# A graph network kernel of seventeen phases: block ends without GpSimd's drain, semaphores cleared by ranges

## The chip, the cores and the metric

The kernel runs on one core of a Trainium2 chip. The core has five engines with instruction queues of their own: TensorE (PE, matrix products; PEld loads its weights), VectorE (DVE), ScalarE (ACT), GpSimd (POOL) and SyncE (SP, which here starts transfers). A q behind an engine's name in a row (POOLq, SPq) marks instructions that its queue alone executes: branches, waits, semaphore operations, starts of transfers. The metric is the time of one execution on the device in microseconds (us); less is better.

## The reference

A graph of 50000 nodes with 128 features each and 25000 edges, sorted by target. Four layers stand one behind another, and behind each a layer norm of input plus output. Cut to what matters:

```python
edge_index = jnp.stack([src, dst])
x = _layernorm(x + _L0(x, edge_index))          # graph convolution: x @ W, weighted sum over edges, batch norm, relu
x = _layernorm(x + _L1(x, edge_index))          # capsule routing: 8 capsules of 16, 4 iterations of
                                                #   scores = <h_dst[row], h_src[col]>, softmax over a row, sum, normalise
x = _layernorm(x + _L2(x, edge_index, edge_attr_128))
                                                # attention over edges (8 heads), messages summed at src, @ Wo,
                                                #   layer norm, 128 -> 512 relu -> 128
x = _layernorm(x + _L3(x, src, dst))            # mean over neighbours, @ W.T, layer norm
```

Gathers (`x[src]`) and sums over edges (`segment_sum`) go through indirect transfers between device memory and the core's memory; everything else is dense work on tiles of 128 partitions.

## The kernel before

`build` calls seventeen phases in a row: constants, ids, order by target, count, rank and sum, moments, order by source, wide order, split of biases, capsules, routing, scores, softmax, message sum, transformer (the feed-forward part), segment sum, mean layer. A phase writes its tensors to device memory, and the next one reads them. Within a phase the engines run side by side over 200 groups of 128 edges or 49 groups of 1024 nodes, and are held together by the phase's semaphores.

Each phase is one block: `with nc.Block() as block:` with a function per engine (`@block.sync`, `@block.vector`, ...). Each engine's instructions stand in the order in which its function issues them; there is no scheduler. The rows name the block's `with` line at its end, so L364 is the end of rank and sum, L1423 of moments, L1639 of capsules, L2035 of routing, L2916 of the transformer phase, L234 of count, L923 of segment sum, L3244 of the mean layer.

At a block's end stands a barrier of the five engines. In the built program it reads so: TensorE, VectorE, ScalarE and SyncE each execute one DRAIN, which waits until the release semaphore is 0 and then adds 1 to the gather semaphore, and one EVENT_SEMAPHORE, which waits for the release. GpSimd executes a DRAIN without any semaphore, then an EVENT_SEMAPHORE that waits until the gather semaphore is 4, and one that sets the release. Then every engine branches into the next block.

Behind each phase's block `clear_semaphores` opens a second one, in which GpSimd alone has work: it sets the semaphores of the phase to zero, since the next phases use the same numbers again. So there are 34 blocks and 34 such barriers. Line 74 is the clear, line 70 the end of the clearing block.

Where GpSimd has scattered rows, its function ends with waits for the last of these transfers. This is the end of it in `rank_and_sum_phase`; moments, capsules, routing, transformer and segment sum end alike:

```python
                pipeline(EG, (gather, 0), (scatter, 3))
                for g in range(EG - US, EG):
                    pool.wait_ge(k.scattered[g % US], stored(g))
```

GpSimd's other work is to generate the descriptors of indirect gathers and scatters (the DMA_INDIRECT rows). In count it issues only sixteen gathers and is then at the block's end; in scores and in the message sum it also runs ahead of the others.

Of the kernel before, what the change touches and what calls it, by code (L numbers as in the profile page):

```python
# [66 lines left out]

def clear_semaphores(nc, sems):

    with nc.Block() as block:  # L70
        @block.gpsimd
        def _(pool):
            for s in sems:
                pool.sem_clear(s)


def fill(k, eng, table, rows, filled):
# [5 lines left out]
def ids_phase(k):  # L83

    nc = k.nc
    with ExitStack() as st:
# [10 lines left out]
        step = k.sem(st, "ids_step")  # L97
        turned = k.sem(st, "ids_turned")
        stored = k.sem(st, "ids_stored")
        with nc.Block() as block:  # L100
            @block.sync
            def _(sp):
                sp.wait_ge(padded, 1)
# [51 lines left out]
def constants_phase(k):  # L155

    nc = k.nc
    with ExitStack() as st:
        it = k.sb(st, "cst_iota", [P, P], I32)
        ih = k.sb(st, "cst_iota_high", [P, NCOL], I32)  # L160
        ip = k.sb(st, "cst_iota_part", [P, 1], I32)
        made = k.sem(st, "cst_made")
        step = k.sem(st, "cst_step")
        with nc.Block() as block:
            @block.gpsimd
            def _(pool):
                nc.gpsimd.iota(it[:, :], pattern=[[1, P]], base=0, channel_multiplier=0).then_inc(made, 1)
                nc.gpsimd.iota(ih[:, :], pattern=[[1, NCOL]], base=0, channel_multiplier=0).then_inc(made, 1)
                nc.gpsimd.iota(ip[:, :], pattern=[[0, 1]], base=0, channel_multiplier=1).then_inc(made, 1)

            @block.vector
            def _(dve):
                nc.vector.memset(k.ones[:, :], 1.0).then_inc(step, 1)
                nc.vector.memset(k.ones_bias[:, :], 1.0)
                nc.vector.memset(k.zeros[:, :], 0.0).then_inc(step, 1)
                nc.vector.memset(k.eps[:, :], EPS).then_inc(step, 1)
                dve.wait_ge(made, 3)

                nc.vector.tensor_copy(k.iota_row16[:, :], it[:, :])
                nc.vector.tensor_copy(k.iota_high16[:, :], ih[:, :])  # L180
                nc.vector.tensor_copy(k.iota_row[:, :], it[:, :]).then_inc(step, 1)
                nc.vector.tensor_copy(k.iota_high[:, :], ih[:, :]).then_inc(step, 1)
                nc.vector.tensor_copy(k.iota_part[:, :], ip[:, :]).then_inc(step, 1)
                dve.wait_ge(step, 6)
                nc.vector.tensor_scalar(k.ident[:, :], k.iota_row[:, :], k.iota_part[:, 0:1], None,
                                        ALU.is_equal).then_inc(step, 1)
                nc.vector.tensor_scalar(k.ident16[:, :], k.iota_row[:, :], k.iota_part[:, 0:1], None, ALU.is_equal)

                nc.vector.tensor_scalar(k.before[:, :], k.iota_row[:, :], k.iota_part[:, 0:1], None,
                                        ALU.is_gt).then_inc(step, 1)  # L190
                nc.vector.tensor_scalar(k.earlier[:, :], k.iota_row[:, :], k.iota_part[:, 0:1], None,
                                        ALU.is_lt).then_inc(step, 1)

                nc.vector.tensor_scalar(k.last_part[:, :], k.iota_part[:, :], float(P - 1), None,
                                        ALU.is_equal).then_inc(step, 1)
                dve.wait_ge(step, 10)
        clear_semaphores(nc, [made, step])


# [13 lines left out]
def count_phase(k, rows):  # L213

    nc = k.nc
    with ExitStack() as st:
# [14 lines left out]
        based = k.sem(st, "cnt_based")  # L231
        filled = k.sem(st, "cnt_filled")
        rooted = k.sem(st, "cnt_rooted")
        with nc.Block() as block:  # L234
            @block.sync
            def _(sp):

# [88 lines left out]
def rank_and_sum_phase(k, order, rows):  # L326

    nc = k.nc
    with ExitStack() as st:
# [21 lines left out]
        s = {x: k.sem(st, "rank_" + x) for x in names}  # L351
# [9 lines left out]
        def stored(g):  # L361
            return out0[g % US] + g // US * 16 * GT + 16 * GT

        with nc.Block() as block:  # L364
            @block.sync
            def _(sp):
                def load_src(g):
# [187 lines left out]
def order_phase(k, order, tag):  # L555
# [3 lines left out]
    nc = k.nc  # L559
    sorted_ = order.payload is not None  # L560
    with ExitStack() as st:
# [5 lines left out]
        same = k.sb(st, tag + "_same", [P, T])  # L567
        pt = k.ps(st, tag + "_pt", [P, 4, 512])
        s = {x: k.sem(st, f"{tag}_{x}") for x in ("loaded", "stored", "step", "turned", "shifted")}
        with nc.Block() as block:  # L570
            @block.sync
            def _(sp):
                if sorted_:
# [151 lines left out]
def message_sum_phase(k, order, table, dest, project, bias, beside, late):  # L725

    nc = k.nc
    with ExitStack() as st:
# [17 lines left out]
        def landed(g):  # L746
            return in0[g % SS] + (g // SS + 1) * 16 * GT

        with nc.Block() as block:
            @block.sync  # L750
            def _(sp):
                def load(g):
# [121 lines left out]
def segment_sum_phase(k, order, table, width, index, dest, tag, weigh, project=None, bias=None,  # L874
# [7 lines left out]
    nc = k.nc  # L882
    with ExitStack() as st:
# [25 lines left out]
        sems = list(s.values())  # L909
# [10 lines left out]
            return {"sync": beside.sync_stages, "vector": beside.vector_stages, "scalar": beside.scalar_stages,  # L920
                    "tensor": beside.tensor_stages}[engine] if beside else ()

        with nc.Block() as block:  # L923
            @block.sync
            def _(sp):
                def load(g):
# [465 lines left out]
def moments_phase(k, ready):  # L1392
# [4 lines left out]
    with ExitStack() as st:  # L1397
# [22 lines left out]
        def nth(n):  # L1420
            return 16 * (n // YS + 1)

        with nc.Block() as block:  # L1423
            @block.sync
            def _(sp):
                def load(n):
# [117 lines left out]
def split_biases(k, st, tag, biases, parts=None):  # L1544
# [7 lines left out]
    with ExitStack() as inner:  # L1552
        step = k.sem(inner, tag + "_step")
        work = k.sb(inner, tag + "_work", [3, 5, D])
        half = k.sb(inner, tag + "_half", [3, 3, D], BF16)
        with nc.Block() as block:
            @block.vector
            def _(dve):
                c = Chain(dve, step, 9 * len(biases) + 1)
                c.begin(0)  # L1560
                for out in parts:
                    ins = v.memset(out[:, :, :], 0.0)
                c.link(ins)
                for rows, w, out in zip(biases, widths, parts):
                    h, r = half[:, :, 0:w], work[:, :, 0:w]
                    c.link(v.tensor_copy(h[:, 0, :], rows))
                    c.link(v.tensor_tensor(r[:, 0, :], rows, h[:, 0, :], ALU.subtract))
                    c.link(v.tensor_copy(h[:, 1, :], r[:, 0, :]))
                    c.link(v.tensor_tensor(r[:, 1, :], r[:, 0, :], h[:, 1, :], ALU.subtract))
                    c.link(v.tensor_copy(h[:, 2, :], r[:, 1, :]))  # L1570
                    c.link(v.tensor_scalar(r[:, 2, :], h[:, 0, :], k.ident[0:3, 0:1], None, ALU.mult))
                    c.link(v.scalar_tensor_tensor(r[:, 3, :], h[:, 1, :], k.ident[0:3, 1:2], r[:, 2, :], ALU.mult,
                                                  ALU.add))
                    c.link(v.scalar_tensor_tensor(r[:, 4, :], h[:, 2, :], k.ident[0:3, 2:3], r[:, 3, :], ALU.mult,
                                                  ALU.add))
                    c.link(v.tensor_copy(out[0:3, :, :], r[:, 4, :].unsqueeze(1).broadcast_to([3, 4, w])))
                c.end()
        clear_semaphores(nc, [step])
# [25 lines left out]
def capsules_phase(k, wide):  # L1604
# [3 lines left out]
    with ExitStack() as st:  # L1608
# [27 lines left out]
        def nth(n):  # L1636
            return 16 * (n // CS + 1)

        with nc.Block() as block:  # L1639
            @block.sync  # L1640
            def _(sp):
                def load(n):
# [208 lines left out]
def wide_order_phase(k, wide):  # L1851
# [4 lines left out]
    with ExitStack() as st:  # L1856
# [13 lines left out]
        pe_ends = [k.ps(st, f"wo_ends_ps{a}", [P, 512]) for a in range(2)]  # L1870
        pe_t = k.ps(st, "wo_t_ps", [P, 2, 2, P])
        s = {x: k.sem(st, "wo_" + x) for x in ("loaded", "step", "rows", "turned", "picked", "ends_turned")}
        with nc.Block() as block:
            @block.sync
            def _(sp):
                for rows, first in ((row4, 0), (next4, 1)):
# [89 lines left out]
def routing_phase(k, wide, steps):  # L1966
# [7 lines left out]
    with ExitStack() as st:  # L1974
# [57 lines left out]
            return 32 * (step * (RU + 1) + sum(len(end_pieces(m)) for m in range(n)))  # L2032
        assert sum(len(end_pieces(n)) for n in range(RU)) == RU + 1

        with nc.Block() as block:  # L2035
            @block.sync
            def _(sp):
                def put_ends(step):
# [336 lines left out]
def scores_phase(k, o, ends):  # L2375
# [4 lines left out]
    with ExitStack() as st:  # L2380
# [24 lines left out]
        def run(*stages):  # L2405
            pipeline(EG, *((lambda g, f=f: f(g, g // 2, g % 2, P), lag) for f, lag in stages))

        with nc.Block() as block:
            @block.sync
            def _(sp):  # L2410
                edge_attr = k.a["edge_attr_128"]
# [248 lines left out]
def softmax_phase(k, ends):  # L2660

    nc = k.nc
    with ExitStack() as st:
# [15 lines left out]
                                               "exp", "shifted", "probs", "back", "unpacked", "put")}  # L2679
        keep, gate, edge, far, row, row_far = ends.keep, ends.gate, ends.edge, ends.far, ends.row, ends.row_far  # L2680
        tiles = k.scores[:, 0:CW * CT, :].rearrange("p (c k) h -> p k h c", c=CW)
        with nc.Block() as block:
            @block.sync
            def _(sp):
                for kt in range(CT):
# [187 lines left out]
def transformer_phase(k, by_src, late):  # L2873
# [7 lines left out]
    with ExitStack() as st:  # L2881
# [31 lines left out]
        def nth(n):  # L2913
            return n // TL * 16 + 16

        with nc.Block() as block:  # L2916
            @block.sync
            def _(sp):
                def load(n):
# [304 lines left out]
def mean_layer_phase(k, own_part, out):  # L3224
# [4 lines left out]
    with ExitStack() as st:  # L3229
# [11 lines left out]
        def nth(n):  # L3241
            return n // ML * 16 + 16

        with nc.Block() as block:  # L3244
            @block.sync
            def _(sp):
                def load(tile, table, what, free):
# [221 lines left out]
```

## Time and profile before

| | us |
|---|---|
| median of 3 runs | 5469.89 (5460.76 to 5470.37) |
| the profiled execution | 5465.91 |
| its span, first to last instruction | 5464.1 |
| busy TensorE / VectorE / ScalarE / GpSimd | 3402.5 / 3850.1 / 2300.0 / 2922.7 |
| mean granted TensorE clock | 0.812 of full speed |

The clock is in shares of 2.4 GHz; 0.50 is the lower of its two levels, 1.2 GHz. Busy times leave out what only the queues execute, barriers and clears among them. The profiled execution lies within the range of the others.

### The profile page before, as it was taken

To read this page: it belongs to the slowest core of one execution; us is meant where nothing else is said; L and a number is where in the kernel's file an instruction comes from. 1 tells how busy PE (TensorE), PEld (TensorE's weight loads), DVE (VectorE), ACT (ScalarE), POOL (GpSimd) and SP (SyncE) were. 2 spreads that over 40 slices of the span, in tenths; PEclk is the share of its full clock that TensorE was granted. 3 is DMA by queue.
4 is the path that set the end of the run, shared out by engine and by line. 5 is a ranking of instruction groups with operands and counts; after the bars stand their busy time and mean duration, and the time that the engine had idled before them with its cause. 6 is when DMAs were issued, how large, how long until landed. Compare 5 with 4: busy or idle time off the path is not lost. (4 is left out here: it accounts for less than half of the span.)

```text
span 5464.1 us, 70158 instructions
## 1 busy us (share of the span) xinstructions
PE 3402.5 (62%) x19808; PEld 2653.6 (49%) x19808; DVE 3850.1 (70%) x11207; ACT 2300.0 (42%) x5320; POOL 2922.7 (53%) x2733
## 2 busy tenths in 40 slices
PE   5788855187712377643267745556999974774543
PEld 1455545177601255543166633334777754664443
DVE  9977768299835467532377767886899964666997
ACT  0344410099800166532123213444666651325776
POOL 3477767335567433257777727665776555550000
PEclk9999978599955689865588867778999987996666
DMA  5566679199857778732367537883555535775564
GB/s 199 150 188 187 188 246 336 58 284 312 260 162 265 243 253 278 249 119 75 86 210 258 186 57 234 277 263 122 179 189 188 179 138 155 248 242 185 208 212 155
DMA packets 684298, 1095.92 MB, mean 201 GB/s; under 512 B 108828, under 2 KB 451919, under 8 KB 677662
## 3 DMA queue, kind: packets, MB, share of 16 engines
q1 hardware_dynamic: 580712, 908.27, 50.7%
q0 software_dynamic: 103200, 183.16, 11.0%
q8 instruction: 162, 2.65, 0.2%
q14 instruction: 224, 1.84, 0.1%
HBM read 664.33 MB, written 439.19 MB: 202 GB/s over the span
## 5 line engine op out<-in xcount | busy, mean ns | idle before, releaser
L2326 PE MATMUL ro_end<-vals,end_mask 128*2 128x128 f32 x1600 | 247.3, 321 | 381.5 <-DVE vals L2190 282.6
L2452 POOL DMA_INDIRECT sc_rows<-layer,node_idx x400 | 390.5, 976 | 128.9 <-issue 121.6
L2326 PEld LDWEIGHTS ro_end<-vals,end_mask 128*2 128x2 f32 x1600 | 149.8, 97 | 469.9 <-DVE vals L2190 293.9
L3058 ACT ACTIVATE tf_hidden<-tf_h_ps,pre_b 128x512 f32<-128x512 f32 x392 | 268.7, 687 | 227.1 <-PE tf_h_ps L3098 210.7
L2352 PE MATMUL ro_acc<-vals,ro_mask 128*126 128x128 f32 x1600 | 247.8, 320 | 186.6 <-ACT ro_square L2284 139.8
L1685 POOL DMA_INDIRECT cap_own<-layer,w_own x200 | 205.3, 1027 | 287.2 <-SPq L1665 237.7
L3110 PE MATMUL tf_o_ps<-pre_w,tf_hidden 128*128 128x128 f32 (+1 forms) x3136 | 358.0, 275 | 0.0
L3098 PE MATMUL tf_h_ps<-tf_x_t,pre_w 128*128 128x512 f32 x784 | 349.1, 598 | 10.2 <-ACT tf_hidden L3058 9.0
L3110 PEld LDWEIGHTS tf_o_ps<-pre_w,tf_hidden 128*128 128x128 f32 (+1 forms) x3136 | 353.9, 192 | 0.5 <-issue 0.5
L2140 POOL TENSOR_TENSOR vals<-ro_both,ro_weight 126x1024 f32<-126x1024 f32 x75 | 144.9, 1932 | 348.4 <-ACT ro_weight L2308 270.3
L2352 PEld LDWEIGHTS ro_acc<-vals,ro_mask 128*126 128x126 f32 x1600 | 229.3, 229 | 209.2 <-issue 174.1
L1188 PE MATMUL ml_conv_out<-pre_mean_wt,ml_conv_tsb 128*128 128x128 f32 (+1 forms) x784 | 176.4, 416 | 232.6 <-DVEq L3282 229.1
L771 POOL DMA_INDIRECT msg_rows<-values,s_eid x200 | 210.8, 1054 | 188.8 <-POOLq L70 103.6
L967 POOL DMA_INDIRECT agg<-mean_sums,d_last x200 | 209.8, 1049 | 174.8 <-ACT mean_sums L1012 127.1
L852 PE MATMUL msg_acc<-msg_pair,msg_vals 128*128 128x512 f32 (+3 forms) x400 | 170.9, 587 | 192.1 <-DVE msg_pair L644 168.0
L2959 POOL DMA_INDIRECT tf_edge_x<-y,tf_src_idx x200 | 200.8, 1004 | 156.7 <-SPq L2936 98.9
L1188 PEld LDWEIGHTS ml_conv_out<-pre_mean_wt,ml_conv_tsb 128*128 128x128 f32 (+1 forms) x784 | 164.7, 319 | 245.7 <-issue 241.3
L700 POOL DMA_INDIRECT msum<-late_sent,s_last x200 | 214.5, 1073 | 113.4 <-issue 109.2
L208 POOL DMA_INDIRECT x_src<-in_x_dram,node_idx x200 | 231.0, 1155 | 81.6 <-issue 59.0
L1595 POOL DMA_INDIRECT sorted<-payload,rank x200 | 230.1, 1150 | 73.5 <-issue 62.2
L2127 POOL DMA_INDIRECT ro_far<-layer,w_far x200 | 216.3, 1081 | 94.0 <-issue 60.2
L2153 POOL DMA_INDIRECT layer<-ro_far,w_last x200 | 215.0, 1075 | 95.3 <-issue 60.3
(491 smaller groups left out, 10948.6 us busy)
## 6 DMA issues: line engine op xcount, KB each, us to landing
ro_mask<-masks SPq DMA_DIRECT2D x100, 504.0 KB, 4.6
layer<-zeros SPq DMA_DIRECT2D x96, 512.0 KB
si_both<-layer SPq DMA_DIRECT2D x48, 1024.0 KB, 6.1
ro_far<-far SPq DMA_DIRECT2D x75, 512.0 KB, 6.4
ro_both<-both SPq DMA_DIRECT2D x75, 512.0 KB, 6.0
agg<-zeros SPq DMA_DIRECT2D x48, 512.0 KB
mom_x<-in_x_dram SPq DMA_DIRECT2D x48, 512.0 KB, 9.4
mom_agg<-agg SPq DMA_DIRECT2D x48, 512.0 KB, 8.0
```

What stands on the lines that cost most here:

```text
L208: k.nc.gpsimd.indirect_dma_start(out=rows[:, t, :], out_offset=None, in_=k.x, in_offset=bass.IndirectOffsetOnAxis(ap=k.node_idx[:, 0, t:t ...
L700: pool.indirect_dma_start(out=self.dest, out_offset=bass.IndirectOffsetOnAxis(ap=self.order.last_idx[:, t:t + 1], axis=0), in_=self.sent[: ...
L1188: mm = self.k.nc.tensor.matmul(self.out[b][0:p, j, :], self.turned_sb[:, 4 * b + j, 0:p], self.weight, start=plain, stop=plain or j == 3, ...
L1595: k.nc.gpsimd.indirect_dma_start(out=k.sorted4[:, :], out_offset=bass.IndirectOffsetOnAxis(ap=k.rank[:, t:t + 1], axis=0), in_=k.payload[: ...
L2127: nc.gpsimd.indirect_dma_start(out=far[real, u, j, :], out_offset=None, in_=k.layer1_halves, in_offset=bass.IndirectOffsetOnAxis(ap=wide.f ...
L2153: nc.gpsimd.indirect_dma_start(out=k.layer1_halves, out_offset=bass.IndirectOffsetOnAxis(ap=wide.last[real, t:t + 1], axis=0), in_=sent[re ...
L2326: mm = nc.tensor.matmul(end_ps[0:2, j, :], k.end_mask[:, t, :], k.vals[:, t, :], start=True, stop=True, skip_group_check=True)
L2352: mm = nc.tensor.matmul(acc[w][real, j, :], mask[:, u, j, :], k.vals[:, tile(n, j), :], start=True, stop=True, skip_group_check=True)
L2452: nc.gpsimd.indirect_dma_start(out=rows[:, g % SC, c * GT + j, :], out_offset=None, in_=k.layer1, in_offset=bass.IndirectOffsetOnAxis(ap=k ...
L3058: nc.scalar.activation(hidden[:, h, b, :], h_ps[b][:, :], ACT.Relu, bias=b1[:, b:b + 1]).then_inc(s["bent"], 1)
L3098: nc.tensor.matmul(h_ps[b][:, :], w1[:, b * P:(b + 1) * P], x_t[:, u, 4 * h:4 * h + 4, :].rearrange("p j e -> p (j e)"), start=True, stop= ...
L3110: mm = nc.tensor.matmul(o_ps[h][0:p, j, :], hidden[:, h, b, j * P:j * P + p], w2[:, b, :], start=b == 0, stop=b == NB - 1)
```

## The change

All blocks are opened with `no_gpsimd_drain=True`, and the clears go by ranges. The diff has the first of the phase blocks; sixteen more lines change in the same way, and nothing else does. In the program after, every line from the clear on stands four lines lower.

```diff
 def clear_semaphores(nc, sems):
 
-    with nc.Block() as block:
+    numbers = sorted(s.num for s in sems)
+    with nc.Block(no_gpsimd_drain=True) as block:
         @block.gpsimd
         def _(pool):
-            for s in sems:
-                pool.sem_clear(s)
+            first = 0
+            for last in range(len(numbers)):
+                if last + 1 == len(numbers) or numbers[last + 1] != numbers[last] + 1:
+                    pool.sem_clear(range(numbers[first], numbers[last] + 1))
+                    first = last + 1
...
-        with nc.Block() as block:
+        with nc.Block(no_gpsimd_drain=True) as block:
             @block.sync
```

The built program shows what the argument does to a block's end. GpSimd's DRAIN is gone; its two EVENT_SEMAPHOREs stay. The other four engines keep a DRAIN, now without semaphores, and behind it stands a new EVENT_SEMAPHORE, which waits until the release is 0 and adds 1 to the gather semaphore. Over the program that is 34 instructions fewer on GpSimd and 34 more on each of the four others. The clears go from 329 to 29.

GpSimd's instructions at the end of rank and sum, before: the last scatter (L401), the branch out of the block, the clears (ISA), and the first transfers of the moments phase (L1595). Drains and waits of their own are not among the rows of an order.

```order
L401 DMA agg<-rank_sums,d_last 50000x128 [waits rank_copied]
L401 DMA agg<-rank_sums,d_last 50000x128 x3
L364 UNCONDITIONAL_BRANCH [waits scattered1,scattered0,scattered2]
L71 UNCONDITIONAL_BRANCH [waits barrier_Pool_Activation_PE_DVE_SP_gather]
L74 ISA x22
L70 UNCONDITIONAL_BRANCH
L1448 UNCONDITIONAL_BRANCH [waits barrier_Pool_Activation_PE_DVE_SP_gather]
L1595 DMA sorted<-payload,rank 25600x4 x8
```

The same place on GpSimd after:

```order
L405 DMA agg<-rank_sums,d_last 50000x128 [waits rank_copied]
L405 DMA agg<-rank_sums,d_last 50000x128 x3
L368 UNCONDITIONAL_BRANCH [waits scattered1,scattered0,scattered2]
L72 UNCONDITIONAL_BRANCH [waits barrier_Pool_Activation_PE_DVE_SP_gather]
L77 ISA
L71 UNCONDITIONAL_BRANCH
L1452 UNCONDITIONAL_BRANCH [waits barrier_Pool_Activation_PE_DVE_SP_gather]
L1599 DMA sorted<-payload,rank 25600x4 x8
```

22 clears became one; the transfers and their waits are the same.

GpSimd at the end of routing, before, with the first gathers of the scores phase (L2452):

```order
L2153 DMA layer<-ro_far,w_last 100000x128 x7
L2035 UNCONDITIONAL_BRANCH [waits scattered2,scattered1,scattered0]
L71 UNCONDITIONAL_BRANCH [waits barrier_Pool_Activation_PE_DVE_SP_gather]
L74 ISA x43
L70 UNCONDITIONAL_BRANCH
L2444 UNCONDITIONAL_BRANCH [waits barrier_Pool_Activation_PE_DVE_SP_gather]
L2452 DMA sc_rows<-layer,node_idx 128x256 x32
```

The same place on GpSimd after:

```order
L2157 DMA layer<-ro_far,w_last 100000x128 x7
L2039 UNCONDITIONAL_BRANCH [waits scattered2,scattered1,scattered0]
L72 UNCONDITIONAL_BRANCH [waits barrier_Pool_Activation_PE_DVE_SP_gather]
L77 ISA x3
L71 UNCONDITIONAL_BRANCH
L2448 UNCONDITIONAL_BRANCH [waits barrier_Pool_Activation_PE_DVE_SP_gather]
L2456 DMA sc_rows<-layer,node_idx 128x256 x32
```

43 clears became three, since the numbers of this phase's semaphores have two gaps. Scores, message sum, transformer, segment sum and mean layer have three ranges too, the eleven other phases one. On the four other engines nothing moves.

## Rows read from the trace of the kernel before

**Rows 1.** The page: busy us (share of the span) xinstructions of each engine.
```profile
PE 3402.5 (62%) x19808; PEld 2653.6 (49%) x19808; DVE 3850.1 (70%) x11207; ACT 2300.0 (42%) x5320; POOL 2922.7 (53%) x2733
```

**Rows 2.** Windows: us, PE, PEld, DVE, ACT, POOL busy (x), PEclk, DMA share, GB/s.
```profile
723.00:728.00 5.00, 0.00 (x0) 0.00 (x0) 0.00 (x0) 0.00 (x0) 0.00 (x0) 0.50 0.00 0
...
4544.30:4550.60 6.30, 0.00 (x0) 0.00 (x0) 0.00 (x0) 0.00 (x0) 0.00 (x0) 0.50 0.00 0
```

**Rows 3.** Line 364: duration ns min/median/max, first and last start us.
```profile
L364 ACTq DRAIN  x1: 288/288/288, 713.7 to 713.7; - x1
L364 POOLq COMPARE_BRANCH  x1: 43/43/43, 723.1 to 723.1; - x1
L364 POOLq DRAIN  x1: 4633/4633/4633, 723.3 to 723.3; - x1
```

**Rows 4.** Lines 1423, 1639, 2035 and 2916: drains at these blocks' ends.
```profile
L1423 SPq DRAIN  x1: 7/7/7, 972.6 to 972.6; - x1
...
L1423 POOLq DRAIN  x1: 7238/7238/7238, 1026.8 to 1026.8; - x1
...
L1639 POOLq DRAIN  x1: 6349/6349/6349, 1551.8 to 1551.8; - x1
...
L2035 POOLq DRAIN  x1: 2007/2007/2007, 2664.6 to 2664.6; - x1
...
L2916 POOLq DRAIN  x1: 6268/6268/6268, 4544.3 to 4544.3; - x1
```

**Rows 5.** Lines 234 and 923: drains at these blocks' ends.
```profile
L234 POOLq DRAIN  x1: 42884/42884/42884, 31.2 to 31.2; - x1
...
L234 DVEq DRAIN  x1: 17/17/17, 185.5 to 185.5; - x1
...
L923 POOLq DRAIN  x1: 7565/7565/7565, 4928.9 to 4928.9; - x1
...
L923 SPq DRAIN  x1: 7/7/7, 4939.9 to 4939.9; - x1
```

**Rows 6.** Line 74: all clears, then by windows: split, capsules, routing, transformer, mean.
```profile
L74 POOLq EVENT_SEMAPHORE_RANGE_CLEAR  x329: 37/38/47, 4.5 to 5463.8; - x165
...
L74 POOLq EVENT_SEMAPHORE_RANGE_CLEAR  x1: 38/38/38, 1073.6 to 1073.6; - x1
...
L74 POOLq EVENT_SEMAPHORE_RANGE_CLEAR  x41: 37/38/43, 1558.3 to 1561.2; - x41
...
L74 POOLq EVENT_SEMAPHORE_RANGE_CLEAR  x43: 37/38/47, 2666.8 to 2669.5; - x43
...
L74 POOLq EVENT_SEMAPHORE_RANGE_CLEAR  x40: 37/38/43, 4550.8 to 4553.3; - x40
...
L74 POOLq EVENT_SEMAPHORE_RANGE_CLEAR  x32: 37/38/38, 5461.8 to 5463.8; - x32
```

**Rows 7.** Line 70: ends of the clearing blocks; the last row behind the split alone.
```profile
L70 POOLq DRAIN  x17: 34/34/108, 4.7 to 5463.9; - x17
L70 SPq EVENT_SEMAPHORE  x17: 17/17/17, 4.9 to 5464.1; - x17
...
L70 PEldq EVENT_SEMAPHORE  x17: 51/51/51, 4.9 to 5464.1; - x17
...
L70 POOLq EVENT_SEMAPHORE  x2: 17/17/17, 1073.7 to 1073.8; - x2
```

**Rows 8.** Timeline of GpSimd: start us, us, engine line op [idle before <-releaser].
```profile
703.02 1.04 POOL L401 DMA_INDIRECT agg<-rank_sums,d_last  x1 [12.03 <-ACT rank_sums L494]
704.36 0.98 POOL L401 DMA_INDIRECT agg<-rank_sums,d_last  x1 [0.30 <-issue]
...
730.50 0.97 POOL L1595 DMA_INDIRECT sorted<-payload,rank  x1 [8.62 <-POOLq L70]
```

**Rows 9.** Busy time by windows at the start of the transformer phase, columns as above.
```profile
3722.00:3772.00 50.00, 35.47 (x187) 25.76 (x188) 38.00 (x126) 15.53 (x27) 37.69 (x32) 0.77 0.40 138
3772.00:3822.00 50.00, 50.00 (x283) 35.78 (x282) 43.05 (x152) 32.96 (x65) 38.43 (x39) 1.00 0.47 153
```

More of the change, by code:

```diff
@@ L163, in constants_phase @@
         step = k.sem(st, "cst_step")
-        with nc.Block() as block:
+        with nc.Block(no_gpsimd_drain=True) as block:
             @block.gpsimd
@@ L233, in count_phase @@
         rooted = k.sem(st, "cnt_rooted")
-        with nc.Block() as block:
+        with nc.Block(no_gpsimd_drain=True) as block:
             @block.sync
@@ L362, in stored @@
             return out0[g % US] + g // US * 16 * GT + 16 * GT
-        with nc.Block() as block:
+        with nc.Block(no_gpsimd_drain=True) as block:
             @block.sync
@@ L569, in order_phase @@
         s = {x: k.sem(st, f"{tag}_{x}") for x in ("loaded", "stored", "step", "turned", "shifted")}
-        with nc.Block() as block:
+        with nc.Block(no_gpsimd_drain=True) as block:
             @block.sync
@@ L747, in landed @@
             return in0[g % SS] + (g // SS + 1) * 16 * GT
-        with nc.Block() as block:
+        with nc.Block(no_gpsimd_drain=True) as block:
             @block.sync
@@ L921, in also @@
                     "tensor": beside.tensor_stages}[engine] if beside else ()
-        with nc.Block() as block:
+        with nc.Block(no_gpsimd_drain=True) as block:
             @block.sync
@@ L1421, in nth @@
             return 16 * (n // YS + 1)
-        with nc.Block() as block:
+        with nc.Block(no_gpsimd_drain=True) as block:
             @block.sync
@@ L1555, in split_biases @@
         half = k.sb(inner, tag + "_half", [3, 3, D], BF16)
-        with nc.Block() as block:
+        with nc.Block(no_gpsimd_drain=True) as block:
             @block.vector
@@ L1637, in nth @@
             return 16 * (n // CS + 1)
-        with nc.Block() as block:
+        with nc.Block(no_gpsimd_drain=True) as block:
             @block.sync
@@ L1872, in wide_order_phase @@
         s = {x: k.sem(st, "wo_" + x) for x in ("loaded", "step", "rows", "turned", "picked", "ends_turned")}
-        with nc.Block() as block:
+        with nc.Block(no_gpsimd_drain=True) as block:
             @block.sync
@@ L2033, in routing_phase @@
         assert sum(len(end_pieces(n)) for n in range(RU)) == RU + 1
-        with nc.Block() as block:
+        with nc.Block(no_gpsimd_drain=True) as block:
             @block.sync
@@ L2406, in run @@
             pipeline(EG, *((lambda g, f=f: f(g, g // 2, g % 2, P), lag) for f, lag in stages))
-        with nc.Block() as block:
+        with nc.Block(no_gpsimd_drain=True) as block:
             @block.sync
@@ L2681, in softmax_phase @@
         tiles = k.scores[:, 0:CW * CT, :].rearrange("p (c k) h -> p k h c", c=CW)
-        with nc.Block() as block:
+        with nc.Block(no_gpsimd_drain=True) as block:
             @block.sync
@@ L2914, in nth @@
             return n // TL * 16 + 16
-        with nc.Block() as block:
+        with nc.Block(no_gpsimd_drain=True) as block:
             @block.sync
@@ L3242, in nth @@
             return n // ML * 16 + 16
-        with nc.Block() as block:
+        with nc.Block(no_gpsimd_drain=True) as block:
             @block.sync
```

## The prediction

> **What bounds the kernel now.** I read the page first for shares: the busiest engine, VectorE, is at work for 3850.1 us of a span of 5464.1, 70% [rows 1]. The reader is to see that no engine fills the span; the program is seventeen phases one behind another, and the chain of waits that ended last reaches only into the last phase, so it can't price a change made at every seam. So I went on to the seams: the answers for the line of each phase's `with nc.Block()`, which list the DRAIN and EVENT_SEMAPHORE instructions of all five engines at that block's end, then those of the block in `clear_semaphores` (lines 70 and 74), and last the windows and the timeline around them.
>
> A seam costs the whole core. Until the slowest of the five engines has reported, none goes on, so whatever the last engine does there is on the path that sets the end, and what the four others do is not. At the end of the ranking block ScalarE drains at 713.7, the latest of the other four. GpSimd waits for its scatters to land until its branch at 723.1, starts its DRAIN at 723.3 and stays in it for 4633 ns [rows 3]. The windows show what else happens in that time: nothing. From 723 to 728 and from 4544.3 to 4550.6 all five engines have 0.00 busy and the DMA share is 0.00 [rows 2].
>
> **Part 1: the GpSimd drains.** The program has 34 blocks: seventeen phases and a clearing block behind each. The change takes GpSimd's DRAIN out of all of them. What it is worth is decided seam by seam: by who comes last.
>
> GpSimd's DRAIN comes last in five phase blocks. Their durations: 4633 ns behind the ranking block [rows 3], 7238 behind the moments block, 6349 behind the capsules block, 2007 behind routing, 6268 behind the transformer block [rows 4]. The others have long been done there: behind the moments block SyncE, the latest of the four, drains at 972.6 and GpSimd at 1026.8 [rows 4]. So nothing is late next in a drain's place; the event instruction behind it can be executed at once. Sum: 4.63 + 7.24 + 6.35 + 2.01 + 6.27 = 26.5 us, all exposed.
>
> Beside other work the drain is worth nothing. In the counting block it is 42.9 us long, from 31.2 on, but VectorE arrives only at 185.5. Behind the segment sum it runs from 4928.9 for 7.6 us to 4936.5, and SyncE arrives at 4939.9 [rows 5]; that cover is 3.4 us thick, so this drain would cost something only if SyncE's last store landed over 3.4 us sooner. Behind scoring and behind the message sum the picture is that of the counting block. In the eight other phase blocks GpSimd is early or its drain has nothing to wait for (34 ns is the usual one in the clearing blocks [rows 7]).
>
> Is the drain a wait that another instruction must then make? Three things could hide in it. Transfers in flight: no, GpSimd has already waited for its scatters' semaphores before the DRAIN starts, and the DMA share is 0.00 during it [rows 2, 3]. A backlog in GpSimd: its instructions inside a block speak against it. Each descriptor generation takes 0.98 us and the next follows after 0.30 (704.36 behind 703.02), and the first one after 12.03 us of idleness takes 1.04 [rows 8]; a backlog or deferred bookkeeping of 4 to 7 us has no room in these gaps. Or cleaning up which only the drain asks for: then it goes with the drain. I take the whole 26.5; the low bound is 0, if the time returns in full in front of GpSimd's next transfer. No bound above 26.5, since nothing but these drains is removed there.
>
> [...]
>
> **Part 2: the clears.** Before, one instruction per semaphore: 329 of 37 to 38 ns each [rows 6]. The step from one to the next is longer: 41 clears start between 1558.3 and 1561.2, 43 between 2666.8 and 2669.5, 40 between 4550.8 and 4553.3, 32 between 5461.8 and 5463.8 [rows 6]; that is 2.9 + 2.7 + 2.5 + 2.0 = 10.1 us over 40 + 42 + 39 + 31 = 152 steps, 66 ns a step. In a clearing block the four other engines have nothing to do but wait, so each step is exposed. Afterwards 29 range clears are left: three in six blocks (routing, scores, message sum, transformer, segment sum, mean layer), one in the eleven others. 300 fewer at 66 ns: 19.9 us.
>
> No row shows a clear over more than one number. Bounds: at best it costs what one does, and the steps removed are the slowest of the four shown (2.9 / 40 = 72.5 ns): 21.8 us gained. At worst it takes 37.5 ns for each number, as the single one does, and only the issue of each instruction is saved: 19.9 - 300 x 0.0375 = 8.6 us. I take 19.9: the row has the name of a range clear even for one number, and it is the same single instruction afterwards.
>
> A clearing block can't fall under a floor that the one with a single clear shows: clear at 1073.6, GpSimd's release at 1073.8 [rows 6, 7]. All seventeen keep that.
>
> **Part 3: what is added.** The four other engines' DRAIN no longer carries the report to the barrier; one EVENT_SEMAPHORE more per engine and block does. Its price by the rows of line 70: from 17 ns on SyncE to 51 on the queue of TensorE [rows 7]. On the path it is one per barrier, for the engine that comes last: 34 x 0.017 = 0.6 us to 34 x 0.051 = 1.7 us, and nothing in the five seams where GpSimd is last. Against it stand GpSimd's own drains in the seventeen clearing blocks, where it is last: 17 x 0.034 = 0.6 us at least. Net: 0.5 us lost, between 1.7 lost and 0.6 gained. No work on tiles is moved or added; each engine's operations stand in the order they had, and transfers start sooner only because their phase does.
>
> **Sum.** 26.5 + 19.9 - 0.5 = 45.9 us. The profiled execution took 5465.9 us, of which 5464.1 are span; the rest is outside and stays. 5465.9 - 45.9 = 5420.0. The median of the three other runs is 4.0 us above the profiled one, and from it the sum gives 5424.0. I forecast 5422, in the middle; its own range is 5413 to 5429.
>
> **Rivals.**
>
> *The drain's time returns in front of GpSimd's next transfer.* For it: I infer from durations, and nothing names what the drain does. Against it: the 0.30 and 1.04 us of rows 8. It would cost where GpSimd leads the next phase, as in the moments phase: its first transfer there starts at 730.50, after 8.62 us [rows 8]. The drains behind ranking and routing return (4.6 + 2.0) and 5422 becomes 5429; if all five return, 5448.
>
> *A range clear costs per number.* 11.3 us of part 2 are not gained: 5433. For it only that no row excludes it; against it that a clear of one number does nothing else already.
>
> *The change doesn't do what it says*, in that GpSimd still waits as long for something else at each seam. Then only part 2 is left: 5422 + 26.5 = 5448 again. [...]
>
> *Slower: TensorE's clock.* Phases start 5 to 9 us earlier relative to each other, and what TensorE did before a phase is not quite the same. The place is the transformer phase: from 3722 to 3772 the granted clock was 0.77 with 35.47 us of TensorE work in 50; from 3772 on it was 1.00 (2.4 GHz) with TensorE busy for 50.00 of 50 [rows 9], so there TensorE is the bound. Work done at the lower level (1.2 GHz, half the clock) takes twice as long. The gain of 45.9 is eaten up once 45.9 us of work, 92 us of time, fall to the lower level, and the kernel is measurably slower (over 0.2%, 11 us, about what a measurement of this kernel can tell from no change) from 57 us of work on: 5479 and more. For it: the clock does stand at the lower level wherever TensorE rests, in every seam too. Against it: it comes back within the first 50 us of the phase, and shorter rests should bring it back rather sooner.
>
> **How the numbers follow.** Forecast 76%; return in front of the next transfer 9% (5429 to 5448); cost per number 7% (5433); no drain gain 3% (5448); the clock 5%, of which 3 end above +0.2% and 2 within it. All but the last are faster by over 0.2%, that is below 5459: 95%, of which I keep 1 for what I don't see and put it to the middle. Faster 0.94, same 0.03, slower 0.03. The range goes from 5410, some 10 below the sum from the profiled run (the runs of before spread over 9.6 us), to 5438, which holds the per-number case and the partial return.
>
> **What would show it.** In the profile after: no DRAIN of GpSimd at any block; behind the five named blocks GpSimd's event instructions within 0.2 us of its branch; 29 range clears of about 38 ns, and no clearing block over 0.7 us from release to release; the first transfer of GpSimd in the moments phase 0.7 to 0.9 us behind the release, as now. The phases between the seams keep their lengths. Wrong would be: a first generation of 4 us or more behind a seam, a gap in front of it, a range clear whose duration grows with its numbers, or a phase that is over 5 us longer than before, which I'd look for in the clock row first.

## The result and the profile after

The changed kernel took 5412.07 us (median of 5 runs, 5408.49 to 5422.76) against 5467.23 us before (5 runs, 5460.76 to 5470.37). The ratio is 0.9906, with a 95% interval of 0.9893 to 0.9920: 51 us less (43.7 to 58.5), where 45.9 had been worked out. The two medians alone differ by 55 us. Its profiled execution took 5408.49 us, of which 5406.8 are span.

Behind the five blocks named there is no drain of GpSimd left. These are GpSimd's rows at the ends of the ranking, moments, capsules, routing and transformer blocks (lines four higher than before; duration ns min/median/max, first and last start us), and they answer to [rows 3, 4]:

```profile
L368 POOLq EVENT_SEMAPHORE  x2: 17/17/17, 719.9 to 720.0; - x2
...
L368 POOLq COMPARE_BRANCH  x1: 38/38/38, 719.8 to 719.8; - x1
...
L1427 POOLq EVENT_SEMAPHORE  x2: 17/17/17, 1016.2 to 1016.3; - x2
...
L1427 POOLq COMPARE_BRANCH  x1: 33/33/33, 1016.0 to 1016.0; - x1
...
L1643 POOLq EVENT_SEMAPHORE  x2: 17/17/17, 1532.2 to 1532.3; - x2
...
L1643 POOLq COMPARE_BRANCH  x1: 38/38/38, 1532.0 to 1532.0; - x1
...
L2039 POOLq EVENT_SEMAPHORE  x2: 17/17/17, 2631.7 to 2631.7; - x2
...
L2039 POOLq COMPARE_BRANCH  x1: 33/33/33, 2631.5 to 2631.5; - x1
...
L2920 POOLq EVENT_SEMAPHORE  x2: 17/17/17, 4502.1 to 4502.1; - x2
...
L2920 POOLq COMPARE_BRANCH  x1: 33/33/33, 4501.9 to 4501.9; - x1
```

From the branch to the release GpSimd now takes 0.2 to 0.3 us. Before it was 4.9 us behind ranking (branch at 723.14, release at 728.06), and over the five seams the difference is 26.7 us. The release is the start of GpSimd's second event instruction.

The clears and the end of the clearing blocks, lines 77 and 71 of the changed kernel, answer to [rows 6, 7]. First all 29 clears, then those with 1 number (behind the split), 22 (ranking) and 41 (capsules) by windows, then the other engines' event instructions, of which there are now two per block:

```profile
L77 POOLq EVENT_SEMAPHORE_RANGE_CLEAR  x29: 43/68/259, 4.6 to 5406.4; - x29
...
L77 POOLq EVENT_SEMAPHORE_RANGE_CLEAR  x1: 44/44/44, 1054.8 to 1054.8; - x1
...
L77 POOLq EVENT_SEMAPHORE_RANGE_CLEAR  x1: 153/153/153, 720.1 to 720.1; - x1
...
L77 POOLq EVENT_SEMAPHORE_RANGE_CLEAR  x1: 259/259/259, 1532.3 to 1532.3; - x1
...
L71 SPq EVENT_SEMAPHORE  x34: 17/17/17, 4.7 to 5406.6; - x34
```

A clear does grow with its numbers, but little: (259 - 44) / 40 = 5.4 ns for each further one, and (153 - 44) / 21 = 5.2. All seventeen clearing blocks together went from 27.4 to 8.1 us, from release to release: 19.2 us less. (These sums are from the trace's start times in ns; a sum over rows rounded to 0.1 us is off by up to 1 us.) None is longer than 0.61 us.

GpSimd's timeline across the seam behind ranking, answering to [rows 8] (start us, us, engine line op, idle before and its releaser):

```profile
717.53 0.98 POOL L405 DMA_INDIRECT agg<-rank_sums,d_last  x1 [0.31 <-issue]
721.27 0.97 POOL L1599 DMA_INDIRECT sorted<-payload,rank  x1 [2.76 <-POOLq L71]
722.55 0.97 POOL L1599 DMA_INDIRECT sorted<-payload,rank  x1 [0.30 <-issue]
```

The idle time ahead of the first transfer fell from 8.62 to 2.76 us, and neither it nor the second one became longer. The drain's time did not come back in front of the next transfer.

### The profile page after: what moved, and what is told of

It reads as the page before. It is cut to its first block and busy times, and to the rows that moved or that the text cites. A ratio compares the mean times of both kernels' runs of the same rounds, so it can differ in the third digit from the quotient of the medians.

```text
span 5406.8 us, 69857 instructions
## 1 busy us (share of the span) xinstructions
PE 3379.7 (63%) x19705; PEld 2652.6 (49%) x19808; DVE 3852.0 (71%) x11207; ACT 2300.4 (43%) x5320; POOL 3050.1 (56%) x2733
## 5 line engine op out<-in xcount | busy, mean ns | idle before, releaser
L212 POOL DMA_INDIRECT x_src<-in_x_dram,node_idx x200 | 343.6, 1718 | 81.9 <-issue 59.9
```

The costliest lines, as they stand in the source:

```text
L212: k.nc.gpsimd.indirect_dma_start(out=rows[:, t, :], out_offset=None, in_=k.x, in_offset=bass.IndirectOffsetOnAxis(ap=k.node_idx[:, 0, t:t ...
```

## The experiments

**The change again and its two halves.** Four kernels beside the kernel before, in five rounds. `after_again` is the changed kernel. `no_drain` is before with the argument at all 34 blocks, which are seventeen `with` lines (the two order phases share one, and the clearing block has one):

```diff
-    with nc.Block() as block:
+    with nc.Block(no_gpsimd_drain=True) as block:
... (the same at the sixteen lines of the phases)
```

`ranges` keeps all drains and has the new clears alone:

```diff
+    numbers = sorted(s.num for s in sems)
     with nc.Block() as block:
         @block.gpsimd
         def _(pool):
-            for s in sems:
-                pool.sem_clear(s)
+            first = 0
+            for last in range(len(numbers)):
+                if last + 1 == len(numbers) or numbers[last + 1] != numbers[last] + 1:
+                    pool.sem_clear(range(numbers[first], numbers[last] + 1))
+                    first = last + 1
```

`five` takes the drain only from the blocks of lines 364, 1423, 1639, 2035 and 2916, not from the clearing blocks behind them.

> The changed kernel once more, beside the three parts below. Its profile shows the phases 38.4 us shorter than before and the clearing blocks 19.0 us; the five drains account for 26.5 of the 38.4. Theory A (the other 12 us are the scatter of single executions): the ratio to before comes out near (5467 - 26.5 - 19.0) / 5467 = 0.9917, and the phases that gave the 12 us (rank, routing, segment sum, transformer) change their surplus from one execution to the next. Theory B (the surplus belongs to the change): ratio near 0.9895, and the same phases are shorter again by the same amounts.

> All 34 blocks without GpSimd's drain, clears one by one as before. Theory A: only the five exposed drains count, 26.5 us: 5441, ratio 0.9952. Theory B (the surplus comes with the drains' going): 5429, ratio 0.993. Theory C (the drain's time returns elsewhere): 5455 or more. If the long descriptor generation of 119.55 us in the count phase comes with the drain's absence there, it is here again and hidden again.

> Clears by ranges, all drains kept. Theory A: 19.0 us, 5448, ratio 0.9965; a clear costs about 43 ns and 5.4 ns for each further number (259 ns for 41 numbers), as in the changed kernel. Theory B': with the clears short the drains grow or a branch target comes late, and less than 12 us are left: over 5455.

> The drain is dropped only behind rank, moments, capsules, routing and transformer, clears one by one. Theory A: all of the drains' gain is here, 26.5 us, 5441, within 3 us of no_drain. Theory B (the surplus comes from the drains beside other work or in the clearing blocks): 5 us or more slower than no_drain. The count phase keeps its drain: no long descriptor generation there, if the drain's absence is its cause.

| kernel | median us | ratio to before (5470.32) | 95% interval |
|---|---|---|---|
| after_again | 5417.68 | 0.9897 | 0.9882 to 0.9912 |
| no_drain | 5440.32 | 0.9944 | 0.9930 to 0.9957 |
| ranges | 5449.51 | 0.9960 | 0.9946 to 0.9973 |
| five | 5466.19 | 0.9992 | 0.9983 to 1.0002 |

`no_drain` and `ranges` came as theory A had them: 30.6 us (23.5 to 38.3) for 26.5, and 21.9 (14.8 to 29.5) for 19.0. Together they are 52.5 us, the size of the whole change. Theory B's 0.993 for `no_drain` lies at the very edge of the interval. `after_again` came as its theory B had it, and its interval leaves out theory A's 0.9917; the third run of the same kernel, below, says the opposite.

`five` was a miss for both theories. It removes the very drains that the whole of part 1 counted, and gives 4 us of 26.5, an amount that can't be told from nothing. It is 26 us slower than `no_drain`, which is what theory B asked for by number (5 or more), but B too let these five drains keep their 26.5. GpSimd's DRAIN rows of the clearing blocks (line 70) behind those five blocks say why:

```profile
L70 POOLq DRAIN  x1: 4633/4633/4633, 727.7 to 727.7; - x1
...
L70 POOLq DRAIN  x1: 7387/7387/7387, 1030.7 to 1030.7; - x1
...
L70 POOLq DRAIN  x1: 6349/6349/6349, 1559.9 to 1559.9; - x1
...
L70 POOLq DRAIN  x1: 2015/2015/2015, 2671.3 to 2671.3; - x1
...
L70 POOLq DRAIN  x1: 6268/6268/6268, 4552.5 to 4552.5; - x1
```

Against [rows 3, 4] three of the five are the same to the nanosecond and the two others within 149 ns. All start 1.5 to 3.0 us after their phase block's release, behind the clears. In the kernel before, the clearing blocks' drains took 34 to 108 ns [rows 7]. So the time was not gone with the phase block's drain: up to 3.0 us later it stood at the next drain, as long as before (4633, 6349 and 6268 ns in both kernels, 7387 for 7238, 2015 for 2007). A backlog that runs off by itself, as my second guess had it, would have shrunk in those 1.5 to 3.0 us. That only a drain can do what fills this time is my inference; no row names what it is. The gain needs the argument at the clearing blocks too, where the profile of before shows drains worth next to nothing.

**What the drain's time goes with.** Two kernels, each run and profiled once (5500.1 and 5477.4 us), with drains of their own in the moments phase. Each is issued behind a wait for all scatters so far to land:

```diff
         # probe, in send_payloads, behind the four scatters of group g
+        if g in (0, 1, 3, 7, 15, 31, 48):
+            pool.wait_ge(k.scattered[RF + g % 2], sent(g))
+            pool.drain()
         # probe, in count_phase, ahead of the block's drain
+                pool.wait_ge(used, T)
         # probe2, in send_payloads instead
+        if g == 29:
+            pool.wait_ge(k.scattered[RF + g % 2], sent(g))
+            pool.drain()
         # probe2, in count_phase, behind each group of four gathers
+                    pool.wait_ge(k.gathered[g % SC], 16 * GT)
+                    pool.drain()
```

> Before, with seven further drains on GpSimd in the moments phase, each behind a wait for all of its scatters to land, 4, 4, 8, 16, 32, 64 and 68 scatters behind the one before it; and in the count phase GpSimd waits for TensorE's last matrix product (at about 176 us, 100 us behind its last gather) ahead of the block's drain. Theory P (the drain cleans up once for all transfers since the last drain): the seven durations rise with the number of scatters, and the count block's drain still takes microseconds after 100 us of idleness. Theory Q (a fixed price of a drain behind any transfer): all seven between 4 and 8 us whatever the number. Theory R (the drain waits for a backlog that runs off by itself): the count block's drain takes 34 ns, since it had 100 us to run off. The moments phase grows by the sum of the seven, 30 to 50 us by Q, since GpSimd sets its end.

The first probe's drains, one window each, behind 4, 4, 8, 16, 32, 64 and 68 scatters:

```profile
L1601 POOLq DRAIN  x1: 369/369/369, 738.8 to 738.8; - x1
...
L1601 POOLq DRAIN  x1: 369/369/369, 751.9 to 751.9; - x1
...
L1601 POOLq DRAIN  x1: 691/691/691, 770.1 to 770.1; - x1
...
L1601 POOLq DRAIN  x1: 1344/1344/1344, 800.0 to 800.0; - x1
...
L1601 POOLq DRAIN  x1: 2651/2651/2651, 856.2 to 856.2; - x1
...
L1601 POOLq DRAIN  x1: 5264/5264/5264, 960.5 to 960.5; - x1
...
L1601 POOLq DRAIN  x1: 5591/5591/5591, 1053.9 to 1053.9; - x1
```

The block's own drain, behind the last four:

```profile
L1424 POOLq DRAIN  x1: 368/368/368, 1066.5 to 1066.5; - x1
```

(5591 - 369) / 64 = 81.6 ns for each scatter since the last drain, and 42 ns beside; every row lies within 5 ns of that line. The seven rise with the number of scatters, as theory P had them (what the drain does in that time, no row names), and the fixed price of theory Q is out. The phase did grow by 35 us (304.5 to 339.3), as Q had it, but the seven drains are only 16.3 us of that and the block's own fell from 7.2 to 0.4. The rest goes with the seven waits put in ahead of them and was not taken apart. The count phase's part of this probe told nothing: its drain took 6052 ns from 175.3 on, but the profile shows the last gathers being generated only then (below), so it was not idle for 100 us.

By that line 200 scatters would cost 16.4 us, but the drain behind the moments block takes 7.2 [rows 4]. The second probe was for that.

> Before, with a drain behind each of the four groups of four gathers in the count phase (each behind a wait for the group to land), and one in the moments phase behind 120 scatters, so that 80 are left for the block's own. The first probe gave 42 ns + 81.6 ns for each of 4 to 68 scatters. Theory L (linear throughout): 42 + 120 x 81.6 = 9830 ns and 42 + 80 x 81.6 = 6570 ns. Theory M (the count starts again at some size, since 200 scatters at once took 7238 ns, as 88 would, 112 too few): 42 + 8 x 81.6 = 695 ns and 6570 ns. The gathers of the count phase: sixteen took 6052 ns, so 42 + 4 x 376 = 1544 ns for each of the four, if the price goes by transfer there too.

Its drain behind 120 scatters, the block's own behind the 80 left, and one behind four gathers in the count phase:

```profile
L1602 POOLq DRAIN  x1: 696/696/696, 923.9 to 923.9; - x1
...
L1425 POOLq DRAIN  x1: 6580/6580/6580, 1032.6 to 1032.6; - x1
...
L246 POOLq DRAIN  x1: 376/376/376, 34.9 to 34.9; - x1
```

Theory M had 695 and 6570 ns, theory L 9830 for the first. For these 16-byte scatters 120 and 200 cost what 8 and 88 do, 112 fewer each time. That the count starts again at every 112 is an extrapolation: no drain behind more than 200 of them was tried. The third row differs from my 1544 ns: four gathers of 512-byte rows cost what four scatters of 16 bytes do, and the three other groups took 364 to 374 ns.

What stays open is how the larger transfers are counted over a whole phase. The segment sum's 200 scatters would cost 7.2 us as the moments' do, and take 7.6. Capsules' 200 indirect transfers (and 50 plain ones) take 6.3. Ranking's 384, less 3 x 112, would cost 4.0 and take 4.6; the transformer's 536, less 4 x 112, 7.2 and take 6.3; routing's 400, less 3 x 112, 5.3 and take 2.0. So the line is shown for the small scatters only, and no run tried to settle the rest.

**A version with fewer clearing blocks.** The section on the kernel before says that each phase's numbers are used again by the next ones. Up to capsules that is not so: the semaphores of the first nine phases and of capsules have numbers of their own, 109 to 228, so nothing has to be cleared until behind capsules. `deferred` does that; `after_third` ran beside it.

```diff
-def clear_semaphores(nc, sems):
-
-    numbers = sorted(s.num for s in sems)
+PENDING = []
+
+
+def clear_semaphores(nc, sems, later=False):
+
+    PENDING.extend(sems)
+    if later:
+        return
+    numbers = sorted(s.num for s in PENDING)
+    PENDING.clear()
... (and later=True at the calls of the eight functions ahead of capsules, as in this one)
-        clear_semaphores(nc, [step])
+        clear_semaphores(nc, [step], later=True)
```

> The changed kernel, without the clearing blocks of the eight functions ahead of capsules (nine blocks); their semaphores have numbers of their own and are cleared behind capsules in one range, 109 to 228. Theory A: nine blocks of 0.45 us go, one clear of 120 numbers comes (43 + 119 x 5.4 = 690 ns in the place of 259): 3.6 us less than the changed kernel by the profile's rows, 0.07%, which the times can't tell from none. Rival: a seam without the second barrier lets the next phase start the same 0.45 us earlier but the phase ends as before, because its transfers set its end: less than 1 us.

> The changed kernel a third time, beside deferred. Theory A (5467 - 45.9): ratio 0.9916. Theory B (6 to 10 us beyond the seams belong to the change): 0.9895 to 0.990 again, as in the two comparisons so far (0.9906, 0.9897).

`deferred` took 5420.88 us, ratio 0.9915 (0.9901 to 0.9929); `after_third` 5419.50 us, 0.9918 (0.9904 to 0.9932), both against 5467.56. They can't be told apart, as expected of 3.6 us, so the times say nothing on theory A against its rival. `after_third` came as its theory A had it, and its interval leaves out theory B. The rows of `deferred` show what was saved at the seams: all clearing blocks together take 4.5 us, against 8.1. The clear of 120 numbers, and SyncE's events at the end of the count block, three clearing blocks into the program, in `deferred`:

```profile
L84 POOLq EVENT_SEMAPHORE_RANGE_CLEAR  x1: 682/682/682, 1538.3 to 1538.3; - x1
...
L245 SPq EVENT_SEMAPHORE  x2: 17/17/17, 95.7 to 184.6; - x2
```

and in `after_third`:

```profile
L238 SPq EVENT_SEMAPHORE  x2: 17/17/17, 97.4 to 185.8; - x2
```

1.2 us are saved over three clearing blocks, 0.4 each, and there they do reach the end of the next phase. No version was shown to beat the changed kernel.

## Why the prediction was right, point by point

The measured time lies in the stated range, on the side of more gain: 51 us by the ratio for 45.9 worked out.

**What bounds the kernel** held at the seams that the runs can price. What the last engine did there was on the path: with the five drains of 26.5 us gone, `no_drain` was 30.6 us (23.5 to 38.3) faster. What an early one did was not: the 42.9 us drain in the count phase gave nothing, since VectorE comes last there, at 185.5 [rows 5] and at 185.7 in the changed kernel.

**The drains** were sized right: 26.5 us worked out, 26.7 read from the five seams, 30.6 (23.5 to 38.3) timed alone. The choice among the three things that could hide in a drain fits the runs as well: in `five` the drains stood unshortened 1.5 to 3.0 us later, and in the probe they took 81.6 ns for each scatter although all had landed. The step that didn't see far enough is "What it is worth is decided seam by seam". The five drains are not a property of their blocks: the rows at the clearing blocks [rows 7] looked like 0.6 us, and without the change there all five come back, as `five` shows. The total was right only because the change takes the drain from every block, which I had counted as worth next to nothing there; that much was luck.

**The clears** were sized right: 19.9 worked out, 19.6 read in `ranges` (27.4 to 7.7 us), 21.9 (14.8 to 29.5) timed alone. The argument for a flat price, "it is the same single instruction afterwards", was wrong in kind. A range clear does cost by its numbers, which I had listed as a sign of being wrong, but 5.4 ns each (259 ns for 41 numbers) and not the 37.5 of the lower bound.

**What is added** was too small, within its bounds. I had a net loss of 0.5 us, between 1.7 lost and 0.6 gained; the traces give 1.3 lost. In the clearing block behind the split of biases, `ranges` (old barrier) goes from clear to release in 0.2 us and the changed kernel in 0.4. These are the clear and GpSimd's events of the first, then of the second:

```profile
L77 POOLq EVENT_SEMAPHORE_RANGE_CLEAR  x1: 44/44/44, 1074.1 to 1074.1; - x1
...
L71 POOLq EVENT_SEMAPHORE  x2: 17/17/17, 1074.3 to 1074.3; - x2
```

```profile
L77 POOLq EVENT_SEMAPHORE_RANGE_CLEAR  x1: 44/44/44, 1054.8 to 1054.8; - x1
...
L71 POOLq EVENT_SEMAPHORE  x2: 17/17/17, 1055.1 to 1055.2; - x2
```

From release to release that is 0.33 and 0.44 us. Over all seventeen clearing blocks `ranges` takes 7.7 us and the changed kernel 8.1, though only the latter drops 17 drains: 0.4 us lost. In the twelve phase blocks where another engine than GpSimd comes last, the release follows the end of that engine's drain by 0.10 to 0.11 us before and by 0.17 to 0.19 in the changed kernel: 0.9 us lost. The durations of 17 to 51 ns that I multiplied are those of the instruction; the report now also comes later by the step to it, 48 to 56 ns from the end of the drain to the start of the event instruction on the last engine of those twelve blocks. ScalarE at the end of ranking, before and then in the changed kernel:

```profile
L364 ACTq DRAIN  x1: 288/288/288, 713.7 to 713.7; - x1
...
L364 ACTq EVENT_SEMAPHORE  x1: 17/17/17, 728.1 to 728.1; - x1
```

```profile
L368 ACTq EVENT_SEMAPHORE  x2: 17/17/17, 711.5 to 720.1; - x2
...
L368 ACTq DRAIN  x1: 299/299/299, 711.1 to 711.1; - x1
```

The operands that the traces keep with each instruction say which one reports: before, the drain at 713.7 has the comparison of the release and the increment of the gather semaphore; in the changed kernel the drain at 711.1 has none, and the event instruction at 711.5 has both. So it is on the four engines at all 34 block ends. In the short clearing block above TensorE's new event instruction starts last, 0.15 us behind the end of GpSimd's clear and 0.165 us ahead of the release, so there GpSimd's own small drain had been off the path and its going gains nothing.

**The rest.** The seams give 26.7 + 19.2 less 0.9 in the phase blocks, 45 us, and the prediction had 45.9. Three comparisons of the changed kernel gave 51, 56 and 45 us (ratios 0.9906, 0.9897, 0.9918), so 0 to 11 us come from inside the phases. The profiles show how much a phase varies by itself, in us from release to release (the last row is the sum over all seventeen, without the five drains where they stand):

| phase | before | ranges | after | after_again | after_third | no_drain | deferred |
|---|---|---|---|---|---|---|---|
| moments | 304.5 | 308.5 | 295.8 | 301.4 | 296.8 | 300.9 | 300.7 |
| routing | 1105.3 | 1102.0 | 1099.0 | 1100.5 | 1096.1 | 1098.1 | 1110.5 |
| scores | 545.9 | 551.4 | 548.3 | 550.5 | 548.1 | 547.9 | 548.5 |
| message sum | 434.9 | 434.8 | 433.9 | 439.3 | 434.9 | 435.7 | 434.4 |
| segment sum | 386.5 | 385.0 | 383.9 | 381.3 | 385.3 | 384.1 | 383.2 |
| all, without the drains | 5410 | 5417 | 5399 | 5414 | 5402 | 5407 | 5420 |

Five us either way is common. The first two columns have the drain (7.2 us in moments, 2.0 in routing). What is left after taking it off leans to the shorter side without drains in the segment sum (2 us). In routing it does so by 3 us in four profiles, but is 9 us longer in `deferred`. The sums overlap: 5410 to 5417 us in the profiles with drains (5416 in `five`), 5399 to 5420 in the five without. So a gain inside the phases is not shown. The clock agrees in direction: the mean granted clock is 0.812 to 0.814 in the five profiles of kernels that keep drains and 0.816 to 0.820 in the five without, and over all executions 0.812 to 0.817 against 0.814 to 0.822; 46 us less of rest at 0.50 account for 0.003 of that, (0.812 x 5464 - 0.50 x 46) / 5418 = 0.815. In the first 20 us of the segment sum it was 0.50 before, in `five` and in both probes and 0.59 in `ranges`, against 0.59 to 0.74 in the five profiles without drains. The first of these windows before and in `after_again` (columns as in [rows 2]):

```profile
4553.60:4573.60 20.00, 13.16 (x50) 11.12 (x51) 8.70 (x10) 3.30 (x10) 6.99 (x7) 0.50 0.53 167
```

```profile
4520.50:4540.50 20.00, 12.34 (x69) 10.02 (x69) 10.88 (x14) 4.14 (x13) 7.18 (x7) 0.74 0.59 186
```

That is the opposite of my slower rival, and the "rather sooner" in its own text. Whether any gain comes from the shorter rests was argued from this and not tried. The prediction's reading that the clock stands at the lower level in every seam holds in the kernel before but for a part of one seam: of the fourteen from 185.6 us on, release to release behind each phase, thirteen have 0.50 and the one from 3215.6 to 3218.3 has 0.61. The windows give 1.00 for the first three, up to 21.5 us, but the trace has no record of the clock before 24.8 us, and the matrix products right behind them were slow: 128x392 in 32 bits took 861 ns at the start of the count phase, and 492 in the ranking phase from 200 to 240 us, where the clock was 1.00.

```profile
L297 PE MATMUL cnt_table<-zeros x4: 861/861/992, 21.7 to 23.7; 128*128 128x392 f32 x4
...
L531 PE MATMUL rank_look<-rank_table_sb,rank_low_hot x40: 492/492/597, 200.3 to 239.4; 128*128 128x392 f32 x40
```

The trace's records of the clock know two levels, 1.00 and 0.50. That work at the lower one takes twice as long can be read from the message sum: the 32-bit products of 384 columns (L852) start 640 ns behind one another at 0.50 and 322 at 1.00. In the count phase the 16-bit products of 392 columns (L305) start at least 165 ns behind one another at 1.00, 2.4 columns a ns; that this is the clock of 2.4 GHz is an estimate, which takes one column for one cycle.

**The rivals.** *The drain's time returns in front of GpSimd's next transfer*: no, the idle time there fell from 8.62 to 2.76 us; in `five` it returned at the next drain. *A range clear costs per number*: yes, at a seventh of the price I gave it. *The change doesn't do what it says*: no, the five seams are 26.7 us shorter. *TensorE's clock*, slower: not seen.

## What to carry to other kernels

In a program of many phases, read the drains and event instructions at each block's end: an engine that waits for its transfers and then drains with all else idle, as GpSimd did here for 4633 ns behind ranking, is paying in full. GpSimd's drain took longer by about 82 ns for each small scatter since the last one (up to 80 of them). Dropped at five phase blocks alone it stood at the next blocks and the gain was 4 us, not to be told from none; dropped at all 34 it was 30.6, so take it from every block or from none of those in a row. Judge it by kernels that lack it, not by the rows of one block. Clearing semaphores by ranges cost 43 to 259 ns a range here (682 for one of 120 numbers) and was worth about 66 ns for each clear saved (19.6 us over 300), with the other engines waiting.

## What the runs showed of the hardware that was not expected

GpSimd's drain took 42 ns and 81.6 ns for each 16-byte scatter since the last drain (4 to 80 of them), though every one had landed; behind 120 and 200 it took what 8 and 88 cost. Four gathers of 512-byte rows cost the same as four of these scatters. Other phases depart from the line, routing by more than half.

In the count phase one generation of descriptors stood for 113 to 123 us in seven of ten profiles, until VectorE's long run of 16-bit compares was over. The changed kernel's timeline of GpSimd there:

```profile
53.05 2.75 POOL L212 DMA_INDIRECT x_src<-in_x_dram,node_idx  x1 [0.30 <-issue]
56.11 119.55 POOL L212 DMA_INDIRECT x_src<-in_x_dram,node_idx  x1 [0.30 <-issue]
175.97 0.94 POOL L212 DMA_INDIRECT x_src<-in_x_dram,node_idx  x1 [0.30 <-issue]
```

The seven are with the drains (`five`, `ranges`, both probes) and without (the changed kernel, `after_third`, `deferred`); before, `no_drain` and `after_again` have none. It ended at 174.3 to 175.7 each time, 0.8 us behind the last of these compares in all seven profiles, and was hidden, since VectorE comes last in that block, 10 us later. Most generations there take 2.75 us beside the compares and 0.94 afterwards, although VectorE is at work then too, on 32-bit tiles. What lets one stand and another pass was not tried. With the drain kept, the drain waits as well, in `five` until 182.9, 2.7 us ahead of VectorE:

```profile
L234 POOLq DRAIN  x1: 151565/151565/151565, 31.3 to 31.3; - x1
```

No run here has such a stand in a phase that waits for its gathers, so what it costs there is not shown.
